# A two-stage gated transformer block: the middle steps of the first half written out instead of looped, on every engine

**Profile.** How to read it: one execution, slowest core, us unless ns; L and a number is a source line. 1 busy time by engine, 2 the same in 40 slices (tenths; PEclk the granted TensorE clock), 3 DMA queues, 4 the chain that set the end, 5 groups by cost and what they waited for, 6 DMA issues and landing times.

```text
span 1645.8 us, 33574 instructions
## 1 busy us (share of the span) xinstructions
PE 1471.2 (89%) x13348; PEld 922.5 (56%) x13458; DVE 842.4 (51%) x1782; ACT 482.8 (29%) x719; POOL 454.5 (28%) x538
## 2 busy tenths in 40 slices
PE   6568999898989998746999999999999999999995
PEld 3334555454545554324667666676676766666763
DVE  1368999898989998754553132131231311311202
ACT  1344455444544443212550211202212112121110
POOL 1156655555556666500221000000000000000100
PEclk9789999899999999967999999999999999999998
DMA  9322333333333322234651101011010020110101
GB/s 354 115 95 78 99 99 105 92 94 92 97 90 97 103 63 56 59 116 145 204 188 39 40 0 66 11 38 38 0 51 25 0 76 0 38 38 1 52 1 38
DMA packets 94841, 123.13 MB, mean 75 GB/s; under 512 B 13328, under 2 KB 71696, under 8 KB 94736
## 3 DMA queue, kind: packets, MB, share of 16 engines
q1 hardware_dynamic: 86672, 99.76, 19.5%
q10 hardware_dynamic: 8064, 21.85, 3.5%
HBM read 84.86 MB, written 18.87 MB: 63 GB/s over the span
## 4 chain that ended last, share of the span: by engine, by line
PE 51%; DVE 1%; issue 1%; ACT 1%; DMA 0%; POOLq 0%; POOL 0%; DVEq 0%; SPq 0%
PE ub L1358 25%; PE yb L1375 24%; PE xbank L1318 1%; PE lb L1338 1%; DVE xT L1194 0%; ACT hT L1137 0%; DVE st L1162 0%; ACT hf L1133 0%; ACT rl L1129 0%; PE lb L1347 0%; DMA x_tiles<-x_scratch 0%; DMA inv_up_or_beta<-in_up_w 0%; DVE hT L1234 0%; POOLq L922 0%; DVE x3o L1179 0%
## 5 line engine op out<-in xcount | busy, mean ns | idle before, releaser
L1234 DVE TENSOR_TENSOR hT<-hf,hT 128x512 bf16<-128x512 f32 x80 | 59.8, 747 | 538.4 <-ACT hT L1137 538.4
L1358 PE MATMUL ub<-xT,up_hi 128*128 128x256 bf16 x2048 | 254.9, 273 | 0.0
L1375 PE MATMUL yb<-down_hi,hT 128*128 128x512 bf16 x961 | 242.0, 379 | 3.3
L1358 PEld LDWEIGHTS ub<-xT,up_hi 128*128 128x128 bf16 x2048 | 200.4, 98 | 36.8
L404 POOL TENSOR_SCALAR kz<-kp,headmask 128x528 f32<-128x528 f32 (+1 forms) x256 | 195.3, 783 | 0.0
L1129 ACT ACTIVATE rl<-ub 128x512 f32<-128x512 f32 x64 | 38.1, 595 | 451.5 <-PE ub L1358 451.5
L1375 PEld LDWEIGHTS yb<-down_hi,hT 128*128 128x128 bf16 x1024 | 99.0, 98 | 103.8
L914 PE MATMUL pvbank<-vbd,probsT 128*32 128x68 f32 x4096 | 96.9, 234 | 47.4 <-DVE pvn L621 38.7
L1358 PE MATMUL ub<-xT,up_lo 128*128 128x256 bf16 x1024 | 132.7, 273 | 0.0
L1375 PE MATMUL yb<-down_lo,hT 128*128 128x512 bf16 x512 | 131.4, 379 | 0.0
L914 PEld LDWEIGHTS pvbank<-vbd,probsT 128*32 128x32 f32 x4096 | 76.1, 112 | 81.7 <-issue 68.8
(11 more groups left out here) (201 smaller groups left out, 2297.5 us busy)
## 6 DMA issues: line engine op xcount, KB each, us to landing
vbd<-vt SPq DMA_DIRECT2D x512, 34.0 KB, 1.9
x_tiles<-x_scratch SPq DMA_DIRECT2D x32, 512.0 KB, 3.3
x_tiles<-in_x SPq DMA_DIRECT2D x16, 512.0 KB, 3.8
ctxa<-in_ctx SPq DMA_DIRECT2D x16, 512.0 KB, 4.8
ctxT<-in_ctxT SPq DMA_DIRECT2D x16, 512.0 KB, 4.4
ctxc<-in_ctx SPq DMA_DIRECT2D x16, 512.0 KB, 3.6
x_scratch<-x3o ACTq DMA_DIRECT2D x16, 512.0 KB, 2.8
out<-x_tiles ACTq DMA_DIRECT2D x16, 512.0 KB, 2.6
```

Of the source, the lines that this page charges most:

```text
L1234: dve.tensor_tensor(hT[s][:, 1, :], hf[:], hT[s][:, 0, :], ALU.subtract).then_inc(S["hid_lo"], 1)
L1358: ins = pe.matmul(ub[:, c % 2, W2 * b:W2 * b + W2], w[wa][:, k, c0 + P * b:c0 + P * b + P], xT[xa][:, k, :], start=(q == 0 and k == 0), st ...
L1375: ins = pe.matmul(yb[:, j, HALF * h:HALF * h + HALF], hT[c % 2][:, xa, W2 * b + P * j:W2 * b + P * j + P], w[wa][:, k0 + b, HALF * h:HALF ...
```

**Starting point.**

| what | value |
|---|---|
| median of 3 runs | 1652.43 us (1650.27 to 1655.01) |
| the profiled execution | 1647.64 us, span 1645.8 us |
| busy in the span | TensorE (PE) 1471.2 us, VectorE (DVE) 842.4 us, ScalarE (ACT) 482.8 us, GpSimd (POOL) 454.5 us |
| granted TensorE clock, mean | 0.947 of full speed |

**Reference program.**

```python
x = x + tanh(g_xattn[0]) * L0_xattn(ctx, ctx, layernorm(x))     # softmax(ctx . xn^T / sqrt(128)) . ctx
x = x + tanh(g_ffn[0])   * L0_ffn(layernorm(x), ...)            # rows quantised to 8 bits, silu(gate) * up, down
x = x + tanh(g_xattn[1]) * L1_xattn(layernorm(x), ctx, ...)     # 8 heads, a window of 16 columns each
x = x + tanh(g_ffn[1])   * L1_ffn(layernorm(x), ...)            # relu(x up)^2 down + routed part, layernorm
```

**Patch.**

`steps` no longer emits a loop. All 20 steps of the first half are written out on all five instruction streams (TensorE, VectorE, ScalarE, GpSimd, and SyncE, which issues the loads), so the code of these streams holds 20 steps where it held 14, counting the looped pair as two. The step number is then a Python integer everywhere, and every wait compares with a constant. The order of the work on each engine stays.

```diff
-def steps(eng, tiles, lag, step):
-
-
-    lead = lag + 2
-    for i in range(lead):
-        step(i, i % 2, i // 2)
-    with eng.Fori(lead // 2, tiles // 2 - 1) as turn:
-        for parity in range(2):
-            step(turn * 2 + parity, parity, turn)
-    for i in range(tiles - 2, tiles + lag):
+def steps(tiles, lag, step):
+    for i in range(tiles + lag):
         step(i, i % 2, i // 2)
...
-                steps(sp, T, LAG, step)
+                steps(T, LAG, step)
...
-                steps(pool, T, LAG, step)
+                steps(T, LAG, step)
...
-                steps(act, T, LAG, step)
+                steps(T, LAG, step)
...
-                steps(dve, T, LAG, step)
+                steps(T, LAG, step)
...
-                steps(pe, T, LAG, step)
+                steps(T, LAG, step)
```

**Forecast.** The prediction took VectorE to bound the middle of the first half and TensorE the second. Removing three jumps of 5.9 us each gave 1652.4 - 17.6 = 1634.8 us, predicted as 1635 us, range 1627 to 1642 us.

**Effect.** New time over old: 0.989, so faster.

| | before | after |
|---|---|---|
| median | 1651.35 us (4 runs, 1647.67 to 1655.01) | 1633.13 us (4 runs, 1632.3 to 1634.45) |
| ratio | | 0.989, 95% interval 0.9867 to 0.9914 |
| the profiled execution, its span | 1647.64 us, 1645.8 us | 1632.74 us, 1631.0 us |
| granted TensorE clock, mean | 0.947 | 0.948 |

The kernel is 18.2 us faster in the medians (1651.35 - 1633.13). The two ranges of times do not overlap. The two profiled executions are 14.9 us apart, since the one of before is among the faster of its kind.

A forecast was written before the change was run, and what follows sets the result against it.

The forecast's parts named there:

- VectorE set the pace: Middle of the first half: VectorE, busy 80 to over 90% of almost every slice, was said to limit the speed.
- the three unexplained stops: Heads of three first-half steps: TensorE stands about 4.3 us each, 12.9 us in all, fitting the loop's three jumps back.
- 5.9 us a jump and 17.6 us in all: Steps 7 to 12, three jumps: 205.02 us against 5 x 37.48 = 187.4 us; 17.6 us, 5.9 each, would go.
- the visible wait: VectorE's waits for scores after TensorE's stops: 13.3 us in five waits, up to 4.4 us, less than the jumps' price.
- a delay of what follows the restart: First half, after a jump: said to make the 17.6 us cost exceed VectorE's visible waits; given no separate size.
- constants in the waits save nothing: First-half waits: constants save nothing more by themselves, as looped steps without a jump run about as fast as straight ones.
- The rival, that longer streams wait for their code: First half: 4.3 us for each of six more steps, 26 us against 17.6 saved, 1661 us; chance of slower 0.03.

**Why the prediction was right.**

**The main cause.** The gain is TensorE's three jumps back from the end of the loop to its head. With TensorE's stream alone written out, and the other four engines still looping, the kernel took 1630.24 us against 1652.69 us for the kernel before beside it; with TensorE alone looped and the other four written out it took 1651.67 us, a ratio of 0.9996 (0.998 to 1.0012). In the trace before, TensorE stood still at each of these jumps for 4.0 to 4.5 us with no semaphore to wait for; the jump instruction itself lasted 4.28, 4.59 and 4.81 us. The forecast was 1635 us, and the measured time 1633.13 us against 1651.35 us.

**That VectorE set the pace, so that a stop of TensorE counts.** That the stop counts held: VectorE did not make up the 4.1 to 4.4 us that it waited for scores behind each stop. That VectorE rather than TensorE sets the pace is not shown: in a step of 37.51 us without a jump VectorE was busy for 35.16 us and TensorE for 34.91 us. The sum needs only that neither has slack.

**That the three unexplained stops were the loop's jumps.** The forecast inferred this from their number and place only. It is shown by the durations of the jump instruction (below) and by a loop with one turn of eight steps on all engines, with no jump back: 1634.2 us and no stop. With two turns of four steps, one jump, the kernel took 1639.01 us (1634.71 to 1643.65), and its trace has one stop and one step of 43.80 us among steps of 37.5 us.

**The size, 5.9 us a jump and 17.6 us in all.** The kernel gained 18.2 us in the medians; the steps with all five stages at work took 17.8 us less. Comparing whole steps with and without a jump was the right measure: the wait visible on VectorE gave 12.8 us for the three jumps (4.06 + 4.42 + 4.34), and was too small. That the sum came so close is in part luck. The five steps from which it was taken lasted 205.02 us before and 184.77 us after, 20.25 us less and not 17.6; steps 4 to 7, which cross no jump, took 2.29 us more (112.54 against 110.25 us). Two steps of 36.1 and 36.6 us lie among those before, and three of 37.2, 36.1 and 36.5 us among steps 9 to 12 after; why they moved is open.

**Why it was more than the visible wait.** The forecast put the rest down to a delay of what follows the restart and did not say of what. Against three steps of 37.51 us without a jump, the three steps across one took 17.9 us more: 12.8 us are the waits for scores, 3.5 us are longer work of VectorE, and 1.6 us are other waits. The longer work looks for the most part like a collision: TensorE's stop holds back VectorE while GpSimd goes on, so that other operations of VectorE fall beside GpSimd's long products. After the second jump a product took 2.53 us instead of 1.06 us, at the same time as a GpSimd product of 2.35 us, and a normalisation 1.24 us instead of 0.82 us; after the first jump the operation so caught took 2.94 us instead of 0.84 us. The rounding, which in a step without a jump runs beside a GpSimd product (at 355.38 us of the kernel after, GpSimd's from 354.23 to 356.40 us) and takes 1.30 us, was 0.92 us shorter. That one causes the other is read from the times and was not tested. TensorE's clock is a further part that no run takes apart: behind the stops it was at the lower of its two levels (granted 0.50 of full speed from 308.5 to 312.0 and from 390.5 to 394.0 us, 0.54 from 470.3 to 474.0 us; half of full speed is 1.2 GHz, full speed 2.4), and the steps across a jump had 0.88 to 0.92 in the mean where one without a jump had 0.95.

**That constants in the waits save nothing.** This held. The run of one turn kept every count in a register and had the whole gain, ratio 0.9889 against 0.989.

**The rival, that longer streams wait for their code.** It was put at 1661 us, with a stop of 4.3 us for each of six more steps. Nothing of it showed: the written-out steps 7 to 8 and 14 to 15 take 37.51 and 37.54 us, and the first product of a step has no "issue" wait left. The code does keep coming in these steps (28 packets of TensorE's instruction queue from 301.02 to 598.40 us), but read in order it stops nothing.

**Why a jump stops an engine.** The trace before has the jump instruction of each engine (columns are count, then shortest, median and longest duration in ns, then first and last start in us; the fourth of each is the loop's end, where no jump is taken):

```profile
L68 PEldq COMPARE_BRANCH  x4: 83/4434/4808, 304.0 to 546.6; - x4
...
L68 DVEq COMPARE_BRANCH  x4: 50/60/67, 304.9 to 547.5; - x4
```

TensorE stands in the jump itself, 4.28 to 4.81 us where it is taken and 0.08 us where it is not; VectorE's takes under 0.07 us. The Trainium skill's page "Runtime: NRT & Kernel Launch", section "Instruction fetch mechanics", says that a taken branch whose target lies outside the window of code held at the engine forces a fetch before it can go on. The trace agrees, since it records fetches as packets of 16 KB on an "instruction" queue. This is TensorE's stop at the second jump, from 386.12 to 390.49 us (packets, MB, and their time as a share of 16 DMA engines):

```profile
q8 instruction: 2, 0.03, 4.6%
```

That queue is TensorE's: it moved 81 packets in the two kernels in which TensorE takes three jumps back in the first half, 78 with one jump and 75 with none. The first stop has one packet, the third two. The other engines share a queue of 8 KB packets, which moved 24 where all four loop over two steps and 34 where they do not. In the kernel before it moved none from 287.5 to 568 us, while they went round the two-step body, and VectorE had no stop of its own; with the four-step body one of its packets falls within VectorE's stop of 2.64 us. So the jumps that stopped an engine are those at which code was fetched. How the two packets' 3.2 us (4.6% of 16 times 4.37 us) make up a jump of 4.59 us stays open.

**What to carry to other kernels.**

Look in the profile for "issue" stops of one engine that recur once a loop turn, and take their price from the spacing of one operation across and without the jump, not from the visible wait alone. Then ask which engine's jump it is: the duration of the loop's jump instruction named TensorE here (4.3 to 4.8 us, under 0.1 us on the four others), and the packets of the instruction queues tell whether code is fetched there; a stop can also stand behind the jump instruction, as VectorE's did with the four-step body. Writing out TensorE's stream alone, or one turn of the body in the loop, gave all that writing out five streams gave. Computing the counts of waits from a register cost nothing measurable.

**What was not expected of the hardware.**

Not every jump of TensorE is visible. The second half's loop jumps too, once every 108 us, and the head of its turn shows no gap. The timeline of TensorE in the kernel before, across the first jump of that loop:

```profile
979.39 1.03 PE L1375 MATMUL yb<-down_hi,hT 128*128 128x512 bf16 x4
980.26 0.34 PE L1338 MATMUL lb<-router_hi,xT 128*128 128x8 bf16 x8
```

The last products of the turn end at 980.42 us by the record, and the first of the next begin at 980.26 us. The jump instruction there takes 0.24 us at most:

```profile
L1015 PEldq COMPARE_BRANCH  x6: 76/208/244, 977.5 to 1518.0; - x6
```

From 965 to 1515 us, across five jumps back, neither instruction queue moves a packet: this loop's body, once read, is not fetched again. So it is not a backlog of long products that hides a restart here; there is no restart to hide. The two-step body of the first half is fetched anew by TensorE in every turn (31 packets from 287.5 to 568 us) and held by the four other engines.

Over the same jump of a two-step body, VectorE lost at most 0.54 us where TensorE lost 4.36 us; with a four-step body VectorE lost 2.64 us and TensorE 3.46 us. At what length of a body an engine begins to fetch it again was not measured.
